# New tables of due times for the four-layer cross-attention, and unread multiplications at both ends

## The diff under test

All tables of due times have new numbers, with the same keys (PERIOD goes from 42.042923 to 41.884769). TensorE gets eight products of 128 columns before its first step, on a zeroed piece of E0_0 which VectorE writes first; their result in PSUM bank 7 is read by nobody. Three steps of the last group get products in front of them (4, 1 and 2, of 256 columns each), written to the bank that the step then overwrites, and issued before TensorE waits for the step's own operands.

```diff
-PERIOD = 42.042923
+PERIOD = 41.884769
 PE_TIME = {
-    "k": {0: (-412.51237, -392.85979, -393.50182, -378.96658)},
+    "k": {0: (-912.0907, -887.72273, -887.26185, -877.6908)},
...
-    "pv": {1: (-307.00785,), 2: (-275.6979,), 3: (-251.97787,)},
-    "wo": {1: (-306.84954,), 2: (-274.17148,), 3: (-249.78271,)},
+    "pv": {1: (-804.52726,), 2: (-772.16911,), 3: (-750.09568,)},
+    "wo": {1: (-803.0544,), 2: (-770.54931,), 3: (-748.48209,)},
...
@@ -636,6 +636,9 @@
 def by_act(g, l, u):
 
     return g in SPLIT and l > 0 and u % 2 == 1
+
+
+FILLS = {("t", NG - 1, 3, 0): 4, ("t", NG - 1, 3, 1): 1, ("wo", NG - 1, 3, 0): 2}
 
 
 def late(g, l):
@@ -785,6 +788,7 @@
         d_setup = signal("d_setup", range(40))
         d_w = signal("d_w", range(3))
         g_one = signal("g_one", range(3))
+        d_blank = signal("d_blank", ["blank"])
         d_lr = signal("d_lr", of(DVE_ORDER, "lr"))
         p_ev = signal("p_ev", of(PE_ORDER, *ON_ACT, *ON_DVE))
         p_s = signal("p_s", of(PE_ORDER, "s"))
@@ -910,7 +914,10 @@
 
         def tensor_program(e):
             w = Engine(e)
-
+            blank = E[0][0][:, 0:128]
+            w.wait_ge(d_blank, "blank")
+            for _ in range(8):
+                e.matmul(psum[:, 7, 0:128], blank, blank, start=True, stop=True)
             for st in PE_ORDER:
                 kind, g, l, u = st
                 s, at = g % NS, bank_of[st]
@@ -919,6 +926,12 @@
                 if kind != "t":
                     emptied(w, [ev for evs in before[st] for ev in evs])
                 cTg, KTg, Vg, VBg = cT[g % NC], KT[g % NK], V[g % NV], VB[g % NVB]
+                if st in FILLS:
+                    w.wait_ge(l_ident, "ident")
+                    w.wait_ge(l_wk[0], 0)
+                    emptied(w, before[st][0])
+                    for _ in range(FILLS[st]):
+                        e.matmul(bank[:, 0:T], ident[:, :], wk0[:, 0, 0:T], start=True, stop=True)
                 if kind == "k":
                     w.wait_ge(l_c[g % NC], g)
                     w.wait_ge(l_wk[u], u)
@@ -1178,6 +1191,7 @@
 
         def vector_program(e):
             w = Engine(e)
+            e.memset(E[0][0][:, 0:128], 0.0).then_inc(d_blank.sem, 1)
             assert vector_setup(e, w) == setup_steps
             scaled = False
             for st in DVE_ORDER:
```

More of the change, by code:

```diff
@@ L65 @@
[L65 to L72, removed]
+    "k": {0: (-801.09518, -786.17084, -784.74364, -766.84378)},
@@ new lines @@
+    "v": {0: (-754.19063, -756.96201, -735.15993, -739.61233, -744.63623, -749.30446)},
+    "k3": {0: (-754.79883,)},
+    "q0": {0: (-762.62273, -760.01947, -762.06707, -762.16184)},
+    "exp": {0: (-750.59164, -750.2082, -751.16155, -753.23552),
+            1: (-713.72943, -718.08753, -715.0508, -717.74648),
+            2: (-684.83702, -686.27188, -687.05346, -678.93134),
+            3: (-659.37614, -654.54598, -662.81439, -657.19667)},
+    "et": {0: (-739.00183, -735.85627, -736.46046, -737.24293),
+           1: (-711.23736, -709.54026, -709.93948, -709.57856),
+           2: (-671.62314, -671.05148, -671.40599, -670.69147),
+           3: (-649.25857, -649.8276, -647.10371, -646.38742)},
@@ L80 @@
[L80 to L87, removed]
@@ new lines @@
+    "sum": {0: (-749.12981, -748.45483, -749.55594, -750.80769),
+            1: (-713.4661, -716.31924, -713.13393, -714.86138),
+            2: (-679.93318, -681.63359, -687.27641, -677.36601),
+            3: (-658.51968, -653.91814, -658.63959, -655.72526)},
+    "rcp": {0: (-744.79803, -745.12774, -749.21239, -750.72977),
+            1: (-713.21631, -715.39912, -712.24495, -713.56734),
+            2: (-678.66306, -680.12485, -681.88486, -675.72986),
+            3: (-657.00621, -653.7623, -657.83713, -654.35889)},
@@ L94 @@
+    "wo0": {0: (-728.04436,)},
+    "ssq": {1: (-718.25473,), 2: (-693.92145,), 3: (-662.28132,)},
+    "sub": {1: (-715.36521, -718.09504, -715.9158, -717.40485),
+            2: (-686.65809, -687.53622, -693.1418, -680.53217),
+            3: (-660.41743, -656.66367, -660.8492, -660.03971)},
+    "wo": {1: (-697.80836,), 2: (-667.32088,), 3: (-636.93424,)},
 }
 POOL_TIME = {
[L96 to L100, removed]
@@ new lines @@
+        "v": {0: (-949.20478, -952.59625, -962.73981, -952.98648, -953.5103, -955.03488)},
+        "k3": {0: (-952.58685,)},
+        "q0": {0: (-972.28763, -988.66118, -988.65118, -983.09982)},
+        "s": {0: (-961.49962, -960.41493), 1: (-876.11145,), 2: (-829.97485,), 3: (-778.47095,)},
+        "t": {0: (-942.89526,), 1: (-854.53475,), 2: (-785.86339,), 3: (-760.54374,)},
+        "pv0": {0: (-910.05804, -923.27389)},
+        "wo0": {0: (-897.61557,)},
+        "x2": {1: (-881.49545,), 2: (-837.21728,), 3: (-784.99695,)},
@@ new lines @@
+        "q": {1: (-877.47841,), 2: (-836.03664,), 3: (-782.45732,)},
+        "pv": {1: (-845.43024,), 2: (-785.16137,), 3: (-759.8464,)},
+        "wo": {1: (-841.71745,), 2: (-785.11339,), 3: (-752.02649,)},
+    },
+    1: {
+        "k": {0: (-984.95415, -995.61219, -973.27677, -987.97638)},
+        "v": {0: (-898.23966, -918.1261, -900.4352, -899.79602, -908.97642, -890.40126)},
+        "k3": {0: (-895.36426,)},
+        "q0": {0: (-948.51428, -992.67848, -948.50428, -924.1957)},
+        "s": {0: (-901.03877, -901.34951), 1: (-860.19981,), 2: (-801.89512,), 3: (-767.02961,)},
+        "t": {0: (-882.14996,), 1: (-826.92541,), 2: (-780.46269,), 3: (-752.59565,)},
+        "pv0": {0: (-873.25573, -876.29999)},
+        "wo0": {0: (-863.39796,)},
+        "x2": {1: (-862.01966,), 2: (-803.10623,), 3: (-765.52301,)},
+        "q": {1: (-861.48825,), 2: (-802.88206,), 3: (-769.39041,)},
+        "pv": {1: (-819.03581,), 2: (-773.19406,), 3: (-751.49562,)},
+        "wo": {1: (-803.27547,), 2: (-773.05437,), 3: (-748.56568,)},
+    },
@@ new lines @@
+    2: {
+        "k": {0: (-952.88612, -932.77742, -952.87612, -919.46968)},
+        "v": {0: (-868.90599, -911.7832, -845.06771, -862.49787, -864.17959, -883.2237)},
+        "k3": {0: (-869.53519,)},
+        "q0": {0: (-902.15979, -904.48203, -878.5793, -925.98417)},
+        "s": {0: (-869.28729, -870.04804), 1: (-830.15756,), 2: (-793.90199,), 3: (-763.32129,)},
+        "t": {0: (-845.3235,), 1: (-814.94278,), 2: (-776.50935,), 3: (-752.49355,)},
+        "pv0": {0: (-843.91147, -844.85939)},
+        "wo0": {0: (-843.58051,)},
+        "x2": {1: (-829.83699,), 2: (-802.71725,), 3: (-769.3594,)},
+        "q": {1: (-835.67535,), 2: (-794.84582,), 3: (-766.83424,)},
+        "pv": {1: (-809.92776,), 2: (-771.83014,), 3: (-750.18251,)},
+        "wo": {1: (-803.48231,), 2: (-770.52684,), 3: (-749.38232,)},
@@ new lines @@
+        "q0": {0: (-878.06062, -870.98955, -874.1464, -869.80338)},
+        "s": {0: (-868.41635, -866.52777), 1: (-831.99694,), 2: (-792.81385,), 3: (-789.90552,)},
+        "t": {0: (-844.69739,), 1: (-813.88951,), 2: (-790.23258,), 3: (-789.1907,)},
+        "pv0": {0: (-834.86126, -844.10799)},
+        "wo0": {0: (-833.08305,)},
+        "x2": {1: (-832.18749,), 2: (-804.02062,), 3: (-790.08897,)},
+        "q": {1: (-832.20046,), 2: (-803.8327,), 3: (-790.07897,)},
+        "pv": {1: (-810.33378,), 2: (-790.20512,), 3: (-788.73685,)},
@@ new lines @@
+        "k3": {0: (-873.85484,)},
+        "q0": {0: (-874.91727, -873.97457, -878.8279, -873.76058)},
+        "s": {0: (-873.33703, -873.37802), 1: (-832.24796,), 2: (-830.82787,), 3: (-821.09065,)},
+        "t": {0: (-844.86083,), 1: (-832.05488,), 2: (-828.67458,), 3: (-797.87892,)},
+        "pv0": {0: (-835.18686, -841.99539)},
+        "wo0": {0: (-833.70016,)},
+        "x2": {1: (-833.03614,), 2: (-831.5996,), 3: (-826.11373,)},
+        "q": {1: (-833.139,), 2: (-831.65467,), 3: (-826.10373,)},
@@ new lines @@
+        "v": {0: (-767.05236, -773.25899, -775.98312, -788.79388, -774.89312, -789.76151)},
+        "k3": {0: (-767.91059,)},
+        "q0": {0: (-796.59465, -825.83938, -825.73172, -822.08525)},
+        "exp": {0: (-778.63435, -791.46511, -795.89662, -774.84009),
+                1: (-730.13877, -724.39315, -719.46762, -729.36573),
+                2: (-688.95027, -689.56031, -693.04841, -689.77739),
+                3: (-659.21124, -661.85448, -660.09766, -658.8067)},
+        "et": {0: (-766.53976, -758.20397, -760.77929, -766.20121),
+               1: (-714.32854, -707.3672, -711.55302, -710.64037),
+               2: (-675.32297, -674.6867, -674.61579, -673.95577),
+               3: (-649.38317, -653.66222, -650.5436, -650.94205)},
@@ new lines @@
+        "pv0": {0: (-754.30553, -756.17453)},
+        "x2": {1: (-737.27189,), 2: (-699.85903,), 3: (-667.62298,)},
+        "q": {1: (-734.85422,), 2: (-699.90449,), 3: (-666.25152,)},
+        "pv": {1: (-704.3522,), 2: (-672.58189,), 3: (-645.38909,)},
+    },
+    1: {
+        "k": {0: (-767.02668, -809.22337, -775.57484, -782.44765)},
+        "v": {0: (-759.27706, -776.53647, -742.19189, -743.99621, -764.86385, -746.65119)},
```

(161 more changed lines are left out.)

547 lines of the change are left out of this document (161 added, 386 removed), and 84 rows, old and new, of tables (DVE_ENDS, PE_ENDS).

## The computation

```python
# layer 0: 16 heads of 64
q, k, v = hidden @ Wq, ctx @ Wk, ctx @ Wv            # 128->1024, 256->1024, 256->1024
logits = einsum('bhqd,bhkd->bhqk', q, k) * 64 ** -0.5
logits = logits + col_bias                           # -20 * (1 - mask) in the columns of two index lists
x = softmax(logits) @ v @ Wo + bo + hidden
# layers 1, 2, 3: 16 query heads of 8, 4 key/value heads
xn = rmsnorm(x, norm_w)
q, k, v = xn @ wq, ctx @ wk, ctx @ wv                # 128->128, 256->32, 256->32
scores = einsum('btgrd,bsgd->bgrts', qg, k) / sqrt(8)
x = x + einsum('bgrts,bsgd->btgrd', softmax(scores), v) @ wo
```

## Where the time went without the edit

| | before |
|---|---|
| median of 3 runs | 1385.8 us (1385.37 to 1388.51) |
| profiled execution | 1386.79 us, span 1385.0 us, mean granted clock 0.997 |
| TensorE products busy | 1362.3 us, 98% |
| TensorE weight loads busy | 1054.5 us, 76% |
| VectorE busy | 1064.5 us, 77% |
| ScalarE busy | 1002.8 us, 72% |
| GpSimd busy | 735.5 us, 53% |
| chain that ended last | TensorE 96%, ScalarE 2%, VectorE 1%, issue 1% |

### Profiler output for the unedited kernel

How to read it: one execution, slowest core, us unless ns; L and a number is a source line. 1 busy time by engine, 2 the same in 40 slices (tenths; PEclk the granted TensorE clock), 3 DMA queues, 4 the chain that set the end, 5 groups by cost and what they waited for, 6 DMA issues and landing times.

```text
span 1385.0 us, 58994 instructions
## 1 busy us (share of the span) xinstructions
PE 1362.3 (98%) x25464; PEld 1054.5 (76%) x25464; DVE 1064.5 (77%) x2257; ACT 1002.8 (72%) x2207; POOL 735.5 (53%) x852
## 2 busy tenths in 40 slices
PE   8999999999999999999999999999999999999996
PEld 6778777777777777777787777777777777777875
DVE  3478777977778877779777779777788777787876
ACT  3577777777777677777677777777776777767885
POOL 5345456555456554466554565454565544655643
PEclk9999999999999999999999999999999999999998
DMA  5010010110000010100100100101010011010000
GB/s 149 18 30 17 18 26 24 27 27 23 27 18 27 27 26 24 28 17 27 27 23 27 27 18 27 27 23 27 18 27 27 23 27 32 12 40 19 7 23 13
DMA packets 46004, 37.03 MB, mean 27 GB/s; under 512 B 17073, under 2 KB 41521, under 8 KB 45745
## 3 DMA queue, kind: packets, MB, share of 16 engines
q1 hardware_dynamic: 44576, 32.89, 8.8%
q10 hardware_dynamic: 1168, 0.36, 0.1%
HBM read 16.42 MB, written 4.19 MB: 15 GB/s over the span
## 4 chain that ended last, share of the span: by engine, by line
PE 96%; ACT 2%; DVE 1%; issue 1%; DMA 0%; POOL 0%; POOLq 0%
PE psum L940 18%; PE psum L928 17%; PE psum L995 10%; PE psum L1013 8%; PE psum L955 8%; PE psum L977 7%; PE psum L1041 7%; PE psum L1005 5%; PE psum L966 5%; PE psum L1049 4%; PE psum L1018 3%; PE psum L947 2%; PE psum L1024 2%; ACT E L1127 1%; ACT E L1122 0%
## 5 line engine op out<-in xcount | busy, mean ns | idle before, releaser
L887 POOL TENSOR_TENSOR E<-E,st 128x512 f32<-128x512 f32 x488 | 497.1, 1043 | 168.3 <-DVE st L1223 157.1
L1122 ACT ACTIVATE E<-E,inv 128x512 f32<-128x512 f32 x384 | 273.4, 722 | 137.3 <-DVE E L1215 135.9
L1211 DVE TENSOR_REDUCE st<-psum 128x8 f32<-128x512 f32 x372 | 240.3, 673 | 148.3 <-PE psum L977 148.0
L1220 DVE TENSOR_REDUCE st<-E 128x8 f32<-128x512 f32 x488 | 321.1, 665 | 34.8 <-ACT E L1115 27.8
L1127 ACT COPY E<-psum 128x512 f32<-128x512 f32 x512 | 275.1, 610 | 35.5 <-PE psum L995 35.4
L940 PE MATMUL psum<-wv,cT 128*128 128x374 f32 (+1 forms) x768 | 273.3, 486 | 0.0
L1215 DVE TENSOR_TENSOR E<-psum,st 128x512 f32<-128x512 f32 x372 | 248.2, 677 | 0.3
L928 PE MATMUL psum<-cT,wk 128*128 128x256 f32 x1024 | 242.4, 385 | 4.8 <-DMA wk<-in_L_xattn_Wk 4.7
L899 POOL TENSOR_TENSOR nt<-nt,powers 128x2 f32<-128x2 f32 (+1 forms) x102 | 19.8, 194 | 424.2 <-DVE nt L1250 402.7
L928 PEld LDWEIGHTS psum<-cT,wk 128*128 128x128 f32 x1024 | 193.0, 191 | 39.5 <-DMA cT<-in_ctx_t 4.7
L940 PEld LDWEIGHTS psum<-wv,cT 128*128 128x128 f32 x768 | 138.1, 189 | 73.2 <-ACT V L1083 8.5
(11 more groups left out here) (63 smaller groups left out, 1613.5 us busy)
## 6 DMA issues: line engine op xcount, KB each, us to landing
KB<-K SPq DMA_DIRECT2D x1536, 8.0 KB
cT<-in_ctx_t SPq DMA_DIRECT2D x32, 256.0 KB, 2.8
xq<-in_x_t SPq DMA_DIRECT2D x32, 128.0 KB, 2.2
out<-xT SPq DMA_DIRECT2D x30, 128.0 KB, 1.8
wk<-in_L_xattn_Wk SPq DMA_DIRECT2D x3, 256.0 KB, 6.0
wv<-in_L_xattn_Wv SPq DMA_DIRECT2D x2, 374.0 KB, 8.7
wq<-in_L_xattn_Wq SPq DMA_DIRECT2D x1, 512.0 KB, 7.7
wo<-in_L_xattn_Wo SPq DMA_DIRECT2D x1, 512.0 KB, 4.5
```

Source lines behind the costliest of these rows:

```text
L887: e.tensor_tensor(E3, E3, wide(stat[s][u][:, 16:24]), ALU.mult).then_inc(g_nrm.sem, 1)
L1122: e.activation(E[s][u][:, :], E[s][u][:, :], ACT.Exp, scale=inv[s][:, u // 2:u // 2 + 1]).then_inc(a_exp.sem, 1)
L1211: e.tensor_reduce(stat[s][u][:, 0:8].rearrange("p (r h) -> p r h", r=2), scores_of[g, l, u], AX, ALU.max).then_inc(d_max.sem, 1)
L1220: e.tensor_reduce(stat[s][u][:, 8:16], heads(E[s][u][:, :]), AX, ALU.add).then_inc(d_sum.sem, 1)
```

## A guess before measuring

TensorE was taken to bound the kernel. From 1385.8 us, less 2.2 us for the fills, 1.0 us for the products at the start and 1.5 us for the tables, it predicted 1381.1 us, range 1376.5 to 1386.5.

## Timing with the edit

New time over old: 0.9979, so close to no change.

The changed kernel takes 1382.35 us in the median of 15 runs (1378.02 to 1387.61), the kernel before 1385.37 us beside it (15 runs, 1383.78 to 1388.54). The ratio is 0.9979, 95% interval 0.9971 to 0.9988: 0.2% or about 3 us faster. The profiled execution took 1383.68 us.

The account below looks back on a forecast made before the run.

Parts of the forecast that it names:

- 2.2 us for the fills: Last group's end: filling products keep TensorE's clock up before the transposes, where 4.67 us busy takes about 2.3; 2.2 us off.
- 1.0 us for the eight unread products at the start: Head: warming TensorE while it waits for its weights returns up to 2.3 us; 1.0 us taken.
- 1.5 us for the tables: Order inside the groups: new orders and bank choices, no matmul removed; an estimate of 1.5 us off.
- a gain of over 0.3%: Whole kernel: faster by over 0.3%, chance 0.50.
- a change within 0.3%: Whole kernel: time within 0.3% of the kernel before, chance 0.40.
- the 2.3 us: Head, first stage: the most that could come back if TensorE is warmed while waiting for its weights.
- they fit into the gap and delay nothing: Before the last transposes: four filling products, 0.9 us in all, fit into an idle gap of 2.05 us.
- at most 3.8 us of TensorE's idle time: From 100 to 1300 us: TensorE busy for 1196.2 of 1200 us, so reordering there regains at most 3.8 us.
- its way to a slower kernel: New orders make TensorE wait some 0.25 us more in each of 32 groups, 8 us: 1390.6 us; slower over 0.3%, 0.10.

## Review

### Why the prediction was right, and where it was wrong

It said 1381.1 us, from 1385.8 less 2.2 us for the fills (the seven unread products in the last group), 1.0 us for the eight unread products at the start and 1.5 us for the tables; the kernel took 1382.35 us, 0.2% under the kernel before. It gave more weight to a gain of over 0.3% (0.50) than to a change within 0.3% (0.40), which is what came. The total is near by luck, because the errors of its terms cancel: added one after the other, the new tables measured 1.4 us more, the products at the start 7.1 us less and the fills 2.35 us more.

**Main cause.** What makes the changed kernel faster are the eight products at the start: TensorE comes to full clock sooner, and the first stage, the key projections of group 0, ends 1.6 us earlier. With the new tables and no fills the kernel takes 1387.1 us without them and 1380.0 us with them; with the fills 1388.3 us and 1382.4 us. The old tables gain 2.4 us from them (1385.8 to 1383.4). The rest of the change gives a part of that back. What each part is worth depends on the others: on the old tables the start gains 2.4 us and the fills 1.1 us more, the latter not clear of noise, and the new tables then change nothing (1382.3 and 1382.4 us).

**The start: the mechanism was right, the term of 1.0 us was too small.** The prediction read from the first stage that TensorE works at half rate there, and took less than half of the 2.3 us for itself because the products are few and transfers might be the limit. They weren't: with the products the first stage's 32 passes took 7.1 to 7.9 us in five traces, without them 8.6 to 9.6 us in four, and it ended 1.6 us earlier on average (12.4 against 14.0 us). Its length follows the clock: the first entry of the clock in a trace is a step to full, at 8.8 us in the kernel before and at 5.5 us in the changed one. 6.91 us at full rate plus half of the time that the stage ran ahead of that entry is an estimate of 8.96 and 7.26 us, against 9.16 and 7.33 us measured, and is as close (within 0.25 us) in all ten traces. The transfer of the weights sets when the stage begins (4.6 to 5.1 us with eight products or none), not how long it takes. Sixteen products let it run at full speed throughout, in 6.9 us, but it began at 7.7 us and ended at 14.6 us, and the kernel was back at 1386.2 us. So the gain comes with the earlier end of the first stage. The Trainium skill, in "TensorE: Matmul & The Clock Gate", section "What's actually happening", says that the throttled state is the default and that activity releases it. The trace agrees: the first products take 0.236 us per pass of 128 columns, where later passes of 256 columns take 0.216 us.

**Open: why 0.9 to 2.4 us at the head go with 6 to 7 us in the medians under the new tables.** The pairs, without and with the products at the start, are 1387.1 and 1380.0 us, 1388.3 and 1382.4 us, and 1383.7 and 1377.9 us where the stalled store was moved. The intervals of the ratios stand 3.6, 2.9 and 2.1 us apart at their nearest, so the gain is sure and its size less so. The granted clock accounts for little: its mean over the runs is 0.9961 and 0.9970 in the first pair (1.2 us), 0.9971 and 0.9983 in the second (1.7 us) and 0.9972 and 0.9977 in the last (0.6 us). Moving the stalled store took the difference from 7.1 only to 5.75 us, less than the runs of one kernel spread. The profiled executions don't show the 6 us at all: in the three pairs the first stage ends 0.9, 2.0 and 2.4 us apart, the last group's layer-0 output 2.3, 2.4 and 3.0 us, and the spans are 1.9, 4.6 and 2.9 us apart; in the middle pair the clock of the slower one also stood at half from 1344 to 1351 us. In the first pair the traced executions are no typical ones, the slowest of five (1382.93 us) against the second fastest of eleven (1384.96 us). TensorE's idle gaps of over 0.15 us between 300 and 1200 us sum up to 3.3 and 4.5 us, 3.8 and 2.7 us, 3.6 and 3.6 us (with and without the products), which doesn't even point one way. So the traces carry a lead of 0.9 to 2.4 us to the last group as 2.3 to 3.0 us; what makes it 6 to 7 us in the medians isn't shown.

**The fills: the sign was wrong.** The step that failed is "they fit into the gap and delay nothing". Without the fills the new tables take 1380.0 us, with them 1382.4 us: they cost 2.35 us where 2.2 us were to be gained (the intervals of the two ratios, 0.9948 to 0.9973 and 0.9971 to 0.9988, just touch). Without the products at the start they cost 1.3 us (1387.1 to 1388.3 us, not clear of noise). Two things were misread. Each float32 product is recorded as two passes, so four fills are 8 x 0.216 = 1.7 us at full clock and not 0.9 us (the first stage, too, is 16 products in 32 passes, which its sum wasn't hurt by). And the fills wait for the bank of their step, whose last holder in the new order is the last subtraction of the scores; TensorE idled for 2.05 us all the same, the granted clock went to 0.50 between 1367 and 1368 us, and the fills began at 1368.9 us at half speed, for 3.78 us, with the transposes behind them. The end took 13.0 us from the last subtraction, and 10.8 us without fills. The idea itself holds where the fills can start: with the old tables the bank was free earlier, the fills began 0.37 us after the scores, took 1.99 us, and the clock stayed at 1.00; the end then took 9.9 us, against 11.3 us with the old tables and no fills (one trace each; the times, 1382.3 and 1383.4 us, don't resolve it). What was not asked is which event lets the fills start.

**The tables: 1.5 us of gain were guessed, and alone they give none.** Alone they measure 1387.1 us, a ratio of 1.0008 (0.9999 to 1.0017); with both sets of products the old tables take 1382.3 us and the new ones 1382.4 us. As they stand, only with the products at the start and no fills are the new ones ahead, 1380.0 against 1383.4 us, with intervals that just overlap. The prediction was right that the middle had at most 3.8 us of TensorE's idle time to give, and that new waits were the danger: idle time there grew to 6.9 us, by 3.1 us, where its way to a slower kernel had 8 us. The largest is one wait: the store of group 2's output stands behind small copies in SyncE's queue and lands at 245 us, where group 5 is to write the same tile, and VectorE and TensorE wait for it, TensorE for 1.2 to 3.1 us in each of five traces. With that store two steps earlier the kernel with the products at the start and no fills went from 1380.0 to 1377.9 us, and the new tables alone from 1387.1 to 1383.7 us, 0.9985 (0.9974 to 0.9995) of the kernel before. So the new tables have something to give, and one entry of theirs took it back.

### What to carry to other kernels

Unread products keep an engine warm only if they can start in the gap: look for what their own wait ends on, count them in passes of the trace, and let them finish before the real operand is there, as twice as many at the start undid nearly the whole gain. In a static order a store is easily put late, since nobody seems to wait for it; look for who reuses its tile, and how long its queue is. Where a change has several parts, time each alone: here one carried the gain, one cost 2.35 us, and the tables gave nothing until one late store of theirs was moved; and the same part was worth 2.4 us beside one set of tables and 6 to 7 us beside the other.

### What the runs showed of the hardware

The granted clock in the window rows reads 1.00 from the start of every trace, also where the passes ran at half rate (8 passes of 256 columns from 4 to 8 us before the change, 0.41 us each against 0.216 us later). The first entry of the clock in the trace of before is at 8.8 us; what stands ahead of it is no measurement. The entry marks the step to full: it came at 7.7 to 10.0 us in the four traces without products at the start, at 4.5 to 6.6 us in the five with eight and at 6.9 us with sixteen, and the first stage's length follows it. The Trainium skill, in "TensorE: Matmul & The Clock Gate", section "Seeing it yourself", warns that the clock's trace events aren't to be fully trusted and that the throttled time is to be checked against what cold work costs. The durations of the passes are such a check, and here they agree with the entries and not with the 1.00 of the window rows.

The clock also fell in the middle of the kernel. With the new tables and the products at the start but no fills, TensorE waited for 2.8 us up to 247.2 us, and the windows behind it read:

```profile
244.00:247.00 3.00, 0.38 (x2) 0.00 (x0) 0.42 (x2) 0.60 (x2) 0.00 (x0) 1.00 0.54 148
247.00:248.00 1.00, 0.79 (x4) 0.74 (x5) 1.00 (x4) 0.08 (x1) 0.75 (x1) 1.00 0.31 108
248.00:251.00 3.00, 3.00 (x36) 1.37 (x34) 1.98 (x6) 1.50 (x3) 2.34 (x3) 0.51 0.07 18
251.00:252.00 1.00, 1.00 (x12) 0.78 (x5) 0.65 (x2) 0.23 (x1) 0.00 (x0) 0.77 0.05 11
```

That was the wait for group 2's store. It left the clock at 1.00 in the other four traces that have it (1.2, 2.1, 2.7 and 3.1 us long). The old tables with both sets of products, which don't have it, had the clock at half from 54.4 to 57.8 us, after a gap of 1.7 us. So one short wait sometimes costs more than itself, and this is a part of the spread of one kernel's runs: the changed kernel's 15 runs have mean clocks from 0.995 to 1.000, at 1387.6 us for the lowest, 1382.1 and 1378.0 us for the two highest. The 4.1 us between these two have another cause, which no run shows.
